# A two-block metaformer with routed experts: one weight piece issued earlier in the queue, and narrower ranked token groups

### What is the reference?

```python
x = x + _L0_conv_ref(_ln_c(x), ...)            # attention and a 1x1 convolution
t = _to_tokens(x); t = t + _L0_ffn_ref(_ln_t(t), ...)

def _L0_ffn_ref(hidden_states, ...):           # T=1024, H=512, E=16, I=1024
    x = _rmsnorm(hidden_states, ln_weight).reshape(-1, H)
    probs = jax.nn.softmax(x @ router_weight, axis=-1)
    top_vals, top_idx = jax.lax.top_k(probs, 4)
    aff = zeros((T, E)).at[arange(T)[:, None], top_idx].set(top_vals)
    gate, up = jnp.split(jnp.einsum('th,ehi->eti', x, gate_up_proj), 2, axis=-1)
    expert_out = jnp.einsum('eti,eih->eth', jax.nn.silu(gate) * up, down_proj)
    routed = jnp.einsum('te,eth->th', aff, expert_out)
    shared = (jax.nn.silu(x @ shared_gate_w) * (x @ shared_up_w)) @ shared_down_w
    return (routed + shared).reshape(B, S, H)
```

### Which lines change?

The sixth shared piece, load_shared(5) with its wait for the first conversion, moves ahead of the transfers of gnw, Wgate and Wsg and of the prefill. The widths of the ranks go from steps of 16 columns to steps of 8; their sum goes from 4304 to 4184, for 4096 tokens placed. The number of blocks in each rank stays as it was, and xs_rows has 128 rows fewer.

```diff
-    SIZES = (320, 304, 304, 304, 288, 272, 272, 272, 256, 256, 256, 256, 240, 240, 240, 224)
+    SIZES = (312, 304, 304, 296, 280, 272, 272, 264, 248, 240, 240, 240, 240, 232, 224, 216)
...
             sp.dma_start(bn_s[:, 1, :], bnb.rearrange("(c p) -> p c", p=P), allow_slow_non_contiguous=True).then_inc(s_par1, 16)
+            sp.wait_ge(s_cv0, 1)
+            load_shared(5)
             sp.dma_start(gnw_s[:, :], gnw.rearrange("(c p) -> p c", p=P), allow_slow_non_contiguous=True).then_inc(s_par1, 16)
             sp.dma_start(wcat[:, :, 0:E1], Wgate.rearrange("(c p) e -> p c e", p=P)).then_inc(s_par1, 16)
             sp.dma_start(wcat[:, :, E1:E1 + 1], Wsg.rearrange("(c p) e -> p c e", p=P), allow_slow_non_contiguous=True).then_inc(s_par1, 16)
             sp.wait_ge(s_zr, 1)
             sp.dma_start(xs_dram.rearrange("(t p) n -> p t n", p=P),
                          zrow.bitcast(I32).unsqueeze(1).to_broadcast([P, XROWS // P, XW // 2])).then_inc(s_zx, 16)
-            sp.wait_ge(s_cv0, 1)
-            load_shared(5)
```

### What did one profiled run look like?

One profiled execution on the slowest core, in us unless ns is written; L12 is line 12 of the kernel. 1 busy time (PEld: TensorE's weight loads), 2 busy tenths in 40 slices (PEclk: granted clock), 3 DMA queues, 4 the chain that ended last, 5 costly groups with the idle time before them and its releaser, 6 DMA issues.

```text
span 1107.9 us, 16231 instructions
## 1 busy us (share of the span) xinstructions
PE 896.8 (81%) x6131; PEld 614.4 (55%) x6135; DVE 670.8 (61%) x1286; ACT 514.4 (46%) x657; POOL 201.1 (18%) x199
## 2 busy tenths in 40 slices
PE   6863899999899999999999999999995223724653
PEld 4321477777556666766677677788783112701211
DVE  5352646835556566566656666556651886777973
ACT  4511241124546445455544555645442797425651
POOL 2000001066001110111111100011111000447554
PEclk8986889999999999999999999999998555656665
DMA  9994000544864765677567776677745354024128
GB/s 336 317 368 149 0 1 1 190 177 169 285 215 135 224 199 180 180 225 221 163 201 229 225 242 207 209 242 244 225 135 150 115 184 168 1 76 152 39 76 190
DMA packets 136786, 195.18 MB, mean 176 GB/s; under 512 B 10017, under 2 KB 85921, under 8 KB 136450
## 3 DMA queue, kind: packets, MB, share of 16 engines
q1 hardware_dynamic: 124544, 163.48, 44.6%
q0 software_dynamic: 11184, 30.33, 10.5%
q10 hardware_dynamic: 978, 0.30, 0.1%
HBM read 145.88 MB, written 48.20 MB: 175 GB/s over the span
## 4 chain that ended last, share of the span: by engine, by line
PE 57%; DVE 16%; DMA 8%; issue 6%; ACT 6%; POOL 3%; another core or an unknown queue 3%; SPq 1%; DVEq 0%; ACTq 0%; POOLq 0%
PE ps L1860 32%; PE ps L1870 15%; DMA xbs<-xs_rows 3%; DVE wbuf L1270 2%; ACT wbuf L805 2%; DMA area<-n_L_ffn_shared_up_w_dram 2%; PE ps L1880 2%; PE ps L1850 2%; PE ps L1782 2%; POOL xg_rows L670 1%; PE ps L1756 1%; DMA area<-og_rows,back 1%; DMA acc_rows<-xbs,slot 1%; POOL area L694 1%
## 5 line engine op out<-in xcount | busy, mean ns | idle before, releaser
L1860 PE MATMUL ps<-area,wbuf 128*128 128x256 f16 (+6 forms) x3840 | 449.3, 278 | 1.1 <-ACT area L795 1.1
L1860 PEld LDWEIGHTS ps<-area,wbuf 128*128 128x128 f16 x3840 | 375.0, 98 | 67.9 <-issue 3.4
L1270 DVE SCALAR_TENSOR_TENSOR wbuf<-area,wbuf 128x2048 f16<-128x2048 f32 x96 | 217.2, 2290 | 109.7 <-ACT wbuf L805 109.7
L1870 PE MATMUL ps<-wbuf,area 128*128 128x512 f16 (+2 forms) x960 | 211.2, 379 | 0.1
L805 ACT ACTIVATE wbuf<-area 128x2048 f16<-128x2048 f32 x96 | 179.9, 1905 | 0.0
L615 POOL DMA_INDIRECT acc_rows<-xbs,slot x40 | 65.5, 1638 | 513.2 <-DVE xbs L1303 348.2
L1870 PEld LDWEIGHTS ps<-wbuf,area 128*128 128x128 f16 (+2 forms) x960 | 96.0, 101 | 106.0 <-DVE area L1259 0.6
L1250 DVE SCALAR_TENSOR_TENSOR hbuf<-ps,sil 128x512 f32<-128x512 f32 (+6 forms) x112 | 61.5, 549 | 80.0 <-PE ps L1860 79.8
L776 ACT ACTIVATE sil<-ps 128x512 f32<-128x512 f32 (+6 forms) x112 | 53.8, 481 | 93.6 <-PE ps L1860 93.4
L783 ACT CAST area<-hbuf 128x512 f16<-128x512 f32 (+2 forms) x48 | 29.1, 607 | 124.5 <-DVE hbuf L1250 124.5
L786 ACT CAST area<-hbuf 128x304 f16<-128x304 f32 (+3 forms) x64 | 27.8, 435 | 99.6 <-DVE hbuf L1250 99.6
(11 more groups left out here) (346 smaller groups left out, 985.5 us busy)
## 6 DMA issues: line engine op xcount, KB each, us to landing
area<-_L_ffn_gate_up_proj_dram SPq DMA_DIRECT2D x128, 512.0 KB, 4.5
area<-in_L_ffn_down_proj_dram SPq DMA_DIRECT2D x32, 1024.0 KB, 7.2
xs_rows<-area SPq DMA_DIRECT2D x1, 17457.0 KB, 52.5
area<-in_L_ffn_Wg_dram SPq DMA_DIRECT2D x8, 1024.0 KB, 5.6
xbs<-xs_rows SPq DMA_DIRECT2D x28, 264.5 KB, 9.0
area<-in_L_ffn_Wd_dram SPq DMA_DIRECT2D x8, 512.0 KB, 6.6
acc_rows<-rtb POOLq DMA_DIRECT2D x1, 2304.0 KB, 15.3
wbuf<-in_x_dram SPq DMA_DIRECT2D x4, 512.0 KB, 5.9
```

The lines of the kernel that those rows point to most:

```text
L1270: dve.scalar_tensor_tensor(out=wbuf[:, at, 1, c * CH:(c + 1) * CH], in0=stage[:, n % NSTG, :], scalar=WSCALE, in1=wbuf[:, at, 0, c * CH:(c ...
L1860: last = pe.matmul(to[:, j * n:(j + 1) * n], wbuf[:, par, wh, n0:n0 + P], xT(at, n)[:, xh * CC + k, :], start=first, stop=(k == CC - 1 and ...
L1870: last = pe.matmul(to[0:m, :], hT(n)[:, kk, hh, b0:b0 + m], wbuf[:, par, wh, n0:n0 + C], start=(kk == 0 and hh == 0 and wh == 0), stop=(kk ...
```

### How fast was the old version?

| what | before |
|---|---|
| median of three runs | 1109.2 us (1108.84 to 1109.54) |
| the profiled execution | 1109.65 us, its span 1107.9 us |
| TensorE matmul busy | 896.8 us, 81% of the span |
| VectorE, ScalarE busy | 670.8 us, 514.4 us |
| chain that ended last, by line | gate and up matmuls (L1860) 32%, down matmuls (L1870, L1880) 17% |
| prefill of xs_rows | one transfer of 17457 KB, 52.5 us from issue to landing |
| low part of the first shared piece (L1040) | from 30.80 us, 2.29 us long |
| earlier shared gate and up pieces | 512 KB each, 15.8 and 12.9 us from issue to landing (medians) |
| conversion of the sixth shared piece (L718) | from 96.55 us, 1.91 us long |
| weight splits of the routed stage (L1270) | 96, six for each of 16 experts |

### What did the forecast say?

The set-up was taken as bound by the sixth piece's late landing, the routed stage by TensorE; 1109.2 - 30 - 7 gave about 1072 us, range 1063 to 1083, with 0.92 for faster by over 0.2%.

### Did it help?

The edit saved 2.5% of the run time.

| what | before | after |
|---|---|---|
| median | 1109.02 us (1107.0 to 1109.54, 4 runs) | 1082.13 us (1077.99 to 1083.35, 4 runs) |
| ratio | | 0.9754, 95% interval 0.9724 to 0.9785 |
| the profiled execution | 1109.65 us, span 1107.9 us | 1083.24 us, span 1081.4 us |
| start to the first gate matmul of the shared expert | 145.0 us | 123.4 us |
| from there to the end of the last routed down matmul | 701.0 us | 694.3 us |

The changed kernel is 27 us faster. The last three rows are stretches of the two profiled executions, read off the start and end times of TensorE's matmuls; they gave 21.6, 6.7 and -1.8 us.

The account below looks back on a forecast made before the run.

Parts of the forecast that it names:

- 30 us at the shared expert's set-up: Shared-expert set-up: 28 us from the removed wait plus 2 us for matmuls at a lower granted clock.
- The piece would be there in time: Shared-expert set-up: sixth piece issued at about 37.8 us, landing in 13 to 16 us, before ScalarE wants it at 66.6.
- The prefill's later end would harm nobody: Transfer queue: prefill ends near 98 us, a few us later; its first reader, the second shared window, comes well behind.
- The wait was worth 28 us: Shared-expert set-up: whole wait for the sixth piece goes; TensorE idle 25.0 us, ScalarE 29.9 us, taken as 28 us.
- Another 2 us from matmuls at a higher clock: Shared-expert set-up: matmuls that ran at a lower granted clock after the long idle give 2 us more.
- The routed stage gives 7 us: Routed stage, bound by TensorE: wide ranks lose 32 columns, worth 2.7 us; narrow ones lose 88, taken as 4.3 us.
- narrow groups: Routed stage: narrow groups begin to wait for gathered rows, so a column gives 0.03 us there instead of 0.084 us.
- An overflow tile might run: Routed stage: tokens exceed a narrower width; 6 MB reload, about 27 us plus 20 us; two tiles give about 1166 us.

### Why the prediction came out as it did

The forecast was 1072 us (1063 to 1083), from 30 us at the shared expert's set-up and 7 us in the routed stage; the kernel took 1082.13 us, at the upper end of that range. The direction held, and so did the two places of the gain; the first gave less than was forecast. The main cause is the early load: **with the sixth piece issued ahead of the prefill, and nothing else changed, the kernel took 1085.43 us against 1107.44, 21.5 us less**; with the narrower widths alone it took 1101.67 us, 5.4 us less.

- *The piece would be there in time.* Right. It went out at 38.47 us, against 37.8 forecast, and landed 6.8 us later, well before ScalarE came to it at 67.69 us; the wait of 29.9 us is gone from the trace. Behind the prefill it had been issued at 42.13 us and landed at about 96.5 us, 2.4 us after the prefill. The Trainium skill, "DMA: Bandwidth & Descriptors", section "Queues, rings and completion order", says that on each DMA engine descriptors are consumed in ring order; the trace agrees, 6.8 us against some 54 us for the same megabyte.
- *The prefill's later end would harm nobody.* Right: it landed at about 93 us, before the 98 us forecast, and the first gate matmul, ahead of the shared window that needs it first, starts at 123.4 us.
- *The wait was worth 28 us, a value between TensorE's 25.0 and ScalarE's 29.9 us of idle time.* This is the term that was mis-sized: the first gate matmul came 21.6 us sooner. TensorE had only 25.04 us to give back, and the 29.9 us were ScalarE's idle time, part of which covered a VectorE chain that ScalarE needs next: a weight split of 2.29 us, a row scaling of 2.3 us and the maximum. In the changed kernel ScalarE waits 7.14 us for that maximum, and TensorE's idle time falls from 25.04 to 2.28 us, 22.8 us less. The other 1.2 us were lost ahead of it, as the attention matmuls before this wait ran that much later in this execution. Moving the row scaling behind the maximum took the 2.28 us away and brought the first gate matmul 2.2 us sooner than in two kernels with the early load that kept it in place and ran on the same chip (119.7 against 121.9 us), with the prefill still in flight.
- *Another 2 us from matmuls at a higher clock.* Wrong: nothing came of it. From the fifth group of attention mixing matmuls to the first gate matmul it took 45.8 us before and after, at a mean granted clock of 0.87 of full speed in both. The fifth group took 3.61 us behind the long wait and 3.44 us behind the wait of 2.28 us, where the two groups ahead of it took 1.98. The groups behind it that waited for ScalarE and VectorE (3.06 and 2.81 us) took 3.19 and 3.47 us, and one without a wait 1.88. So the short waits that stayed went, like the long one, with matmuls partly at the lower of the two clock levels, 1.2 GHz.
- *The routed stage gives 7 us.* It gave 6.7 us in the profiled pair, which is in part luck: from the first gate matmul to the last routed down matmul, two further kernels with the narrower widths, one with the piece behind the prefill and one with the row scaling moved, took 697.6 and 697.4 us, where the early load with the old widths took 701.3 on the same chip: 3.7 and 3.9 us. The mechanism is the forecast's. The 120 columns fewer, in 192 matmuls per expert, gave 10.1 us of gate and up busy time in the profiled pair, and the waits for gathered rows took 2.8 us back (6.3 to 9.1 us): 1.9 us of it in the ranks of 256 columns and fewer, as the forecast had it for narrow groups, and 0.9 us in the second rank, which it had not. In the two further kernels these waits were 11.2 us, against 6.0 with the old widths. Requesting the rows one weight piece sooner cut the waits to 0.7 us, the routed stage from 694.3 to 687.0 us and the kernel to 1072.16 us, so the lateness of the requests is what the narrow ranks, and the second rank, waited for.
- *An overflow tile might run.* None did: 96 weight splits, as before. So no run shows the price of some 47 us a tile, nor the 20 us of conversion and matmuls in it.
- The last 260 us were 1.8 us longer in this profile; over the six profiles they took 258.7 to 263.7 us with no order in it, and no run shows why.

How most of the 21.6 us could have been read beforehand: the Trainium skill, "Perfetto Trace Analysis", section "Optimization Strategy", says to look for the gaps on the engine that one is optimizing for, and for what blocks it. Here that gap is TensorE's 25.04 us, and it can shrink only until the next input is late. In the kernel before, VectorE's maximum was ready at 75.13 plus 0.42 us, or 75.6 us. ScalarE's exponential and copy took some 0.8 us from the end of the conversion to the matmuls (98.46 to 99.23 us), so without the piece's wait these could not start before some 76.4 us, about 23 us sooner than 99.23.

### What carries over to other kernels?

A removed wait is worth only what is left of it once the next input is late, not its own length: before pricing it, look up when each other input was ready in the old trace, in particular work of other engines that was hidden under the wait. Put small transfers that somebody waits for ahead of a bulk prefill in the same queue. And where a stage that is bound by matmuls gets narrower, look at when the transfers that feed it are requested: here a gather placed one piece sooner in the queue shortened the routed stage by 7.3 us, where all the columns that were cut had given 6.7.

### What did the runs show of the hardware?

- The wait for the second rank's gathered rows cost more than its length. In the changed kernel, after 4.00 us of idle time, TensorE's eight transposes took 1.03 us, against 0.62 us after a wait of 0.69 us with the rows requested sooner. The granted clock from there to the first rank's down stage was 0.91 of full speed, against 1.00. From the start of the last group of the shared expert's down matmuls to the first rank's down stage the changed kernel took 33.5 us; with the rows requested sooner it took 28.9 us, 4.6 us less, where the wait itself shrank by 3.3 us. The other 1.3 us lie in the two groups shown.

```profile
275.81 1.03 PE L1850 MATMUL ps<-ident,xbs 128*128 128x128 f16 x8 [4.00 <-DMA xbs<-xs_rows]
276.64 7.47 PE L1860 MATMUL ps<-area,wbuf 128*128 128x312 f16 x48
```

The same two groups with the rows requested sooner:

```profile
271.12 0.62 PE L1850 MATMUL ps<-ident,xbs 128*128 128x128 f16 x8 [0.69 <-DMA xbs<-xs_rows]
271.58 6.52 PE L1860 MATMUL ps<-area,wbuf 128*128 128x312 f16 x48
```

- A piece behind a 17 MB transfer in one queue held up the queue itself: its issue took 40.49 us in the kernel before and, ahead of that transfer, 1.35 us in the changed one.
